# States of the gated recurrence scanned by block, paired reciprocals, and a low part taken from PSUM

**Trace summary.** One profiled execution on the slowest core, in us unless ns is written; L12 is line 12 of the kernel. 1 busy time (PEld: TensorE's weight loads), 2 busy tenths in 40 slices (PEclk: granted clock), 3 DMA queues, 4 the chain that ended last, 5 costly groups with the idle time before them and its releaser, 6 DMA issues. The chain is left out here.

```text
span 1370.0 us, 51284 instructions
## 1 busy us (share of the span) xinstructions
PE 1338.6 (98%) x21228; PEld 899.6 (66%) x21228; DVE 1060.9 (77%) x2716; ACT 797.1 (58%) x2741; POOL 825.6 (60%) x707
## 2 busy tenths in 40 slices
PE   8999999999999999999999999999999999989998
PEld 6556666666666666666666666666666645766776
DVE  5756878787878787878787878787767788999662
ACT  4388475656666666666666666666656634334342
POOL 3155665656556565756565656565646757878673
PEclk9999999999999999999999999999999999999999
DMA  9681141414131413131323222321215354778673
GB/s 371 244 295 37 26 71 26 72 26 72 26 72 26 72 31 67 33 64 35 62 41 57 41 56 41 56 39 27 45 22 101 93 110 121 259 218 287 207 264 123
DMA packets 304297, 134.75 MB, mean 98 GB/s; under 512 B 273073, under 2 KB 275249, under 8 KB 300866
## 3 DMA queue, kind: packets, MB, share of 16 engines
q1 hardware_dynamic: 303600, 131.10, 37.2%
q10 hardware_dynamic: 466, 0.38, 0.1%
HBM read 80.07 MB, written 51.38 MB: 96 GB/s over the span
## 5 line engine op out<-in xcount | busy, mean ns | idle before, releaser
L815 ACT ACTIVATE hs<-pre 128x64 f16<-128x64 f32 x512 | 131.2, 256 | 388.6 <-DVE pre L1611 382.3
L1418 DVE RECIPROCAL gates<-gates 128x64 f32<-128x64 f32 x480 | 244.8, 531 | 0.0
L1625 DVE TENSOR_TENSOR hs<-konst,hs 128x64 f16<-128x64 f32 x512 | 114.7, 224 | 118.5 <-ACT konst L816 118.4
L529 PEld LDWEIGHTS aux<-hs,scanS 128*128 128x128 f16 x4096 | 138.3, 96 | 69.6 <-ACT hs L815 6.5
L529 PEld LDWEIGHTS recb<-hs,scanS 128*128 128x128 f16 x4080 | 137.9, 96 | 69.7 <-ACT hs L815 6.5
L1128 POOL TENSOR_SCALAR hbuf<-hbuf,sup 128x512 f32<-128x512 f32 (+2 forms) x61 | 94.0, 1542 | 131.5 <-ACT hbuf L820 131.5
L529 PE MATMUL aux<-hs,scanS 128*128 128x16 f16 x4096 | 140.4, 169 | 3.9 <-ACT konst L816 1.9
L529 PE MATMUL recb<-hs,scanS 128*128 128x16 f16 x4080 | 139.9, 169 | 1.4 <-ACT hs L815 1.2
L540 PE MATMUL aux<-hs,scanS 128*128 128x32 f16 x4096 | 141.1, 176 | 0.0
L540 PE MATMUL recb<-hs,scanS 128*128 128x32 f16 x4080 | 140.6, 176 | 0.0
L1136 POOL TENSOR_TENSOR gates<-gates 128x512 f32<-128x512 f32 x60 | 76.2, 1269 | 87.9 <-DVE gates L1418 87.9
(11 more groups left out here) (285 smaller groups left out, 3562.8 us busy)
## 6 DMA issues: line engine op xcount, KB each, us to landing
xt<-in_x SPq DMA_DIRECT2D x64, 256.0 KB, 3.9
out<-scanS SPq DMA_DIRECT2D x63, 256.0 KB, 3.0
n_d<-nst SPq DMA_DIRECT2D x60, 256.0 KB, 3.1
x_d<-xt SPq DMA_DIRECT2D x60, 256.0 KB, 4.3
xt<-x_d SPq DMA_DIRECT2D x28, 512.0 KB, 5.7
stage<-in_w SPq DMA_DIRECT2D x11, 1024.0 KB, 7.3
xw<-n_d SPq DMA_DIRECT2D x14, 512.0 KB, 6.0
late<-n_d SPq DMA_DIRECT2D x14, 512.0 KB, 6.3
```

The source lines that it names most:

```text
L529: nc.tensor.matmul(sums[t % 2][:, m, 0, :], wh_lo[:, k, m * P:(m + 1) * P], hs[:, k, 0, :], start=False, stop=False, skip_group_check=True)
L815: nc.scalar.activation(hs[:, :, 0, :], pre[t % 2][:], ACT.Tanh, scale=unscale).then_inc(s_h, 1)
L1418: nc.vector.reciprocal(piece, piece).then_inc(s_r, n)
L1625: nc.vector.tensor_tensor(hs[:, :, 1, :], hps, hs[:, :, 0, :], ALU.subtract).then_inc(s_hs, 1)
```

**Timings so far.**

- time, median of 3: 1369.32 us (1368.58 to 1373.5)
- the profiled execution's own time / span: 1371.97 / 1370.0 us
- TensorE busy: 1338.6 us (98%)
- VectorE busy: 1060.9 us (77%)
- ScalarE busy: 797.1 us (58%)
- GpSimd busy: 825.6 us (60%)
- mean granted TensorE clock: 0.989

**Computes.**

```python
# x: (16, 512, 512): batch B, token T, channel D; cond: (16, 512)
x = x + _L0(x, cond)        # x * (1 + sigmoid(silu(cond W1) W2)): a gate per batch and channel
x = x + _L1(x, cond)        # h_t = tanh(x_t Wx + b + h_(t-1) Wh), 512 steps one after the other
x = x + _L2(x, cond)        # gated cumulative sum, below
x = x + _L3(x, cond)        # x (base + A_b B_b^T), rank 8, A_b and B_b made from cond

def _L2(x, h0):
    f = sigmoid(x Wf + bf);  i = sigmoid(x Wi + bi);  gate_sum = f + i + EPS
    forget_norm, input_norm = f / gate_sum, i / gate_sum
    new_info = input_norm * (x Wh + bh)
    log_ret = log(forget_norm + EPS)
    log_cumprod = cumsum(log_ret, axis=1)
    padded = concatenate([zeros, log_cumprod])
    # weight of token s = product of the shares of s and of ALL later tokens, whatever t is
    scaling = exp(log_cumprod[:, -1:] - padded[:, :-1])
    return cumsum(scaling * new_info, axis=1) + exp(log_cumprod) * h0
```

**Change tried.** In the recurrence the state is now scanned within the block (`sweep`, with the state of the block before carried in), and the in-block suffix multiplies the scanned state. So in a batch only a multiplication by the later blocks' product is left, on VectorE, in place of GpSimd's multiplication and VectorE's 512-token scan. Columns of the gate sum are multiplied in pairs (`pair`), the product of 256 columns is inverted in 4 pieces, and GpSimd gets the two inverses by two more multiplications. ScalarE makes a shifted copy of the shares for the sweep. The low part of the rank-8 result is made by VectorE from PSUM; ScalarE's copy of it to SBUF falls away. Tables are laid out anew, x2 of chunk 0 is stored a block later, and the matmuls that only keep TensorE at work go from 3 to 4 a step where they stand.

```diff
-PIECES = 8
-PW = TOK // PIECES
+PIECES = 4
+PAIRED = TOK // 2
+PW = PAIRED // PIECES
...
-DVE_LATE = {0: [("r", 3, 7), ("a", 1)], 1: [("n", 2)], 2: [("p", 1, 0)], 3: [("n", 3)], 4: [("p", 1, 1)], 5: [("p", 2, 0)], 6: [("p", 2, 1)],
...
+DVE_LATE = {0: [("n", 2)], 1: [("v", 2, 0), ("n", 3)], 2: [("v", 2, 1), ("v", 3, 0)], 3: [("v", 3, 1)], 4: [("p", 1, 0)], 5: [("p", 1, 1)],
...
+            23: [("s", 2), ("b", 2)], 24: [("r", 2, 0), ("r", 2, 1)], 25: [("r", 2, 2), ("r", 2, 3)], 26: [("x1", 3), ("n", 1)],
+            27: [("v", 1, 0), ("v", 1, 1)], 28: [("s", 3)], 29: [("r", 3, 0), ("r", 3, 1)], 30: [("r", 3, 2), ("r", 3, 3)], 31: [("p", 0, 1)]}
...
-                            keep_clock_wide(3)
+                            keep_clock_wide(4)
...
                 nc.scalar.activation(gst[:, m, :, 1:SEG], fbuf[:, m % 2, :].rearrange("p (b t) -> p b t", t=TS), ACT.Copy, bias=EPS2).then_inc(s_g, 1)
+                act.wait_ge(s_g, C * b + m + 1)
+                nc.scalar.copy(rbuf[:, m % 2, :].rearrange("p (b t) -> p b t", t=TS), gst[:, m, :, 0:TS]).then_inc(s_gp, 1)
...
                 nc.scalar.copy(ysh[b % 2], yp[b % 2]).then_inc(s_yh, 1)
-                if b >= 2:
-                    act.wait_ge(s_yl, b - 1)
-                nc.scalar.copy(yf[b % 2], yp[b % 2]).then_inc(s_yf, 1)
...
             def shares(b, m):
                 pool.wait_ge(s_r, PIECES * (C * b + m + 1))
-                nc.gpsimd.tensor_tensor(ibuf[:, m % 2, :], ibuf[:, m % 2, :], rbuf[:, m % 2, :], ALU.mult).then_inc(s_in, 1)
-                nc.gpsimd.tensor_tensor(fbuf[:, m % 2, :], fbuf[:, m % 2, :], rbuf[:, m % 2, :], ALU.mult).then_inc(s_fr, 1)
...
+                for e in range(2):
+                    nc.gpsimd.tensor_tensor(shared[:, e * PAIRED:(e + 1) * PAIRED], paired[m % 2],
+                                            rbuf[:, m % 2, (1 - e) * PAIRED:(2 - e) * PAIRED], ALU.mult).then_inc(s_rr, 1)
+                pool.wait_ge(s_rr, 2 * (C * b + m + 1))
+                nc.gpsimd.tensor_tensor(ibuf[:, m % 2, :], ibuf[:, m % 2, :], shared, ALU.mult).then_inc(s_in, 1)
+                nc.gpsimd.tensor_tensor(fbuf[:, m % 2, :], fbuf[:, m % 2, :], shared, ALU.mult).then_inc(s_fr, 1)
+
+            def carry_out(b, m):
+                pool.wait_ge(s_V, 2 * (C * b + m + 1))
+                nc.gpsimd.tensor_tensor(carried[:, m, :], nst[:, m, :].rearrange("p (b t) -> p b t", t=TS)[:, :, TS - 1],
+                                        gst[:, m, :, TS], ALU.mult).then_inc(s_cr, 1)
...
-            def times_n(k):
...
-                nc.gpsimd.tensor_tensor(part, part, left[:, m, b, 0:blocks].unsqueeze(2).to_broadcast([P, blocks, TS]), ALU.mult).then_inc(s_u, 1)
...
-            def y_low(b):
...
-                nc.gpsimd.tensor_tensor(ysl[b % 2], yf[b % 2], ysh[b % 2].bitcast(F32), ALU.subtract).then_inc(s_yl, 1)
...
+            def pair(b, m):
+                dve.wait_ge(s_gs, C * b + m + 1)
+                nc.vector.tensor_tensor(paired[m % 2], rbuf[:, m % 2, 0:PAIRED], rbuf[:, m % 2, PAIRED:TOK], ALU.mult).then_inc(s_pp, 1)
...
+            def carry_in(b, m):
...
+                nc.vector.scalar_tensor_tensor(first, carried[:, m, :], ratio[:, b:b + 1], first, ALU.mult, ALU.add).then_inc(s_ci, 1)
+
+            def sweep(b, m, h):
...
+                cols = slice(h * PAIRED, (h + 1) * PAIRED)
+                nc.vector.tensor_tensor_scan(nst[:, m, cols], rbuf[:, m % 2, cols], bank[GROUPS.index(("c", m)) % C][:, cols],
+                                             0.0, ALU.mult, ALU.add).then_inc(s_V, 1)
...
+            def later_blocks(b, first, end):
+                dve.wait_ge(s_F, rank(end - 1, next(h for h in range(3) if b < group[h].stop)))
+                nc.vector.tensor_copy(ahead[b % 2][:, first:end, :], left[:, first:end, b, :]).then_inc(s_lf, 1)
...
             def hidden(k):
...
-                nc.vector.tensor_tensor_scan(total, konst[:], nin[b % 2][:, m, :], 0.0, ALU.mult, ALU.add).then_inc(s_H, 1)
...
+                by_block, total = (s.rearrange("p (q t) -> p q t", t=TS) for s in (nin[b % 2][:, m, :], aux[:]))
+                nc.vector.tensor_tensor(total, by_block, ahead[b % 2][:, m, :].unsqueeze(2).to_broadcast([P, NBLK, TS]), ALU.mult).then_inc(s_H, 1)
                 loaded(dve, "x", k)
                 dve.wait_ge(s_H, k + 1)
-                nc.vector.tensor_tensor(xin[b % 2][:, m, :], xin[b % 2][:, m, :], total, ALU.add).then_inc(s_x3, 1)
+                nc.vector.tensor_tensor(xin[b % 2][:, m, :], xin[b % 2][:, m, :], aux[:], ALU.add).then_inc(s_x3, 1)
+
+            def y_low(b):
...
+                nc.vector.tensor_tensor(ysl[b % 2], yp[b % 2], ysh[b % 2].bitcast(F32), ALU.subtract).then_inc(s_yl, 1)
...
             def last_info(m, h):
...
+                nc.vector.tensor_tensor(info, cand[:, m, side[h]], ilast[m][:, side[h]], ALU.mult).then_inc(s_n, 1)
...
+                nc.vector.tensor_tensor_scan(nst[:, m, side[h]], rlast[m][:, side[h]], info, 0.0, ALU.mult, ALU.add).then_inc(s_V, 1)
...
-            decays(last - 1, 1, 1)
+            decays(last - 1, 1)
+            suffix(last - 1, 2, 0)
+            suffix(last - 1, 2, 1)
+            suffix(last - 1, 2, 2)
+            suffix(last - 1, 2, 3)
```

More of the change, by code:

```diff
@@ L257, in build @@
         d_x, d_n, d_X = ([sem(f"r_d_{s}{m}") for m in range(C)] for s in ("x", "n", "X"))
-        s_S, s_t, s_vs, s_F = (sem("u_" + s) for s in "s_S s_t s_vs s_F".split())
+        s_S, s_t, s_vs, s_F, s_pp, s_rr, s_ci, s_V, s_cr, s_gp = (sem("u_" + s) for s in "s_S s_t s_vs s_F s_pp s_rr s_ci s_V s_cr s_gp".split())
         l_z = sem("l_z")
@@ L393, in leftovers @@
             def leftovers(b):
+                spill_X(b, 0)
+                if b + XT < NBLK:
+                    load_x(b + XT, 0)
                 spill_n(b, 1)
@@ L434, in _ @@
                         sp.dma_start(xs_d[:, n], src).then_inc(d_xs, 16)
-                within(j - 1)
+                spill_n(j - 1, 0)
             last = NBLK - 1
@@ L715, in last_free @@
                 before, chunk = GROUPS[3 * C + n] if n < C else LAST_GROUPS[n - C]
-                read = s_fs if n >= C and before == "f" else emptied(before)
-                pe.wait_ge(read, C * (b - 1 if n < C else b) + chunk + 1)
+                if n >= C and before == "f":
+                    pe.wait_ge(s_fs, C * b + chunk + 1)
+                else:
+                    pe.wait_ge(*emptied(before, C * (b - 1 if n < C else b) + chunk + 1))
             def last_high(n):
@@ L882, in forget_half @@
                                      ACT.Copy, bias=EPS2).then_inc(s_g, 1)
+                act.wait_ge(s_in, final(m, h))
+                act.wait_ge(s_g, final(m, h))
+                nc.scalar.copy(rlast[m][:, side[h]].rearrange("p (b t) -> p b t", t=TS), gst[:, m, group[h], 0:TS]).then_inc(s_gp, 1)
             def total_half(m, h):
                 act.wait_ge(s_S, scanned(m, h))
-                nc.scalar.activation(left[:, m, group[h], last - 1], sfx[:, m % 2, group[h], 1], ACT.Copy, scale=sup[:, C - 1:C]).then_inc(s_t, 1)
+                nc.scalar.activation(left[:, m, group[h], last - 1], suffix_of(m, h)[:, :, 1], ACT.Copy, scale=sup[:, C - 1:C]).then_inc(s_t, 1)
             def weight_up(n):
@@ L993, in _ @@
                     ends = TOTALS if j + 1 < NBLK else TOTALS_LAST
-                    if t in ends and j - (1 if t > 20 else 2) >= 1:
-                        total_share(j - (1 if t > 20 else 2), ends[t])
+                    if t in ends and j - ends[t][0] >= 1:
+                        total_share(j - ends[t][0], ends[t][1])
             def last_n(m):
-                act.wait_ge(s_n, final(m, 0))
+                act.wait_ge(s_vs, final(m, 0))
                 if m == 0:
@@ L1180, in _, with low @@
                 weight_low(n)
+            def low(j, m):
+                if j + 2 < NBLK:
+                    x1_low(j + 2, m)
             for j in range(1, NBLK):
-                if j >= 2:
-                    shares(j - 2, 3)
                 for m in range(C):
                     x2_low(j - 1, m)
-                    if j >= 2 and m == 1:
-                        suffix_share(j - 2, 1)
+                    if j >= 2 and m >= 2:
+                        carry_out(j - 2, m)
                 if j == 1:
@@ L1191, in _ @@
                 if j >= 2:
+                    add_P(j - 2, 0)
+                    suffix_share(j - 2, 1)
                     add_P(j - 2, 1)
@@ L1208, in _ @@
                         weight_low(n)
-                low(0)
+                low(j, 0)
+                shares(j - 1, 0)
+                if j >= 2:
+                    suffix_share(j - 2, 3)
                 add_h(j, 1)
-                shares(j - 1, 0)
-                low(1)
                 shares(j - 1, 1)
-                low(2)
+                low(j, 1)
+                low(j, 2)
+                carry_out(j - 1, 0)
                 add_h(j, 2)
-                low(3)
                 shares(j - 1, 2)
```

(106 more changed lines are left out.)

171 lines of the change are left out of this document (81 added, 90 removed), and 8 rows, old and new, of the table DVE_LATE.

**Estimate beforehand.** TensorE was taken to bound the recurrence, and VectorE to be 95% busy in the early batches. Terms -9 + 3 + 2 + 1 = -3 us, with perhaps 2 us more gained, gave 1364 us, between 1353 and 1376.

**Effect.** New time over old: 1.022, so slower.

The changed kernel takes 1401.34 us (median, 1398.32 to 1402.56) against 1370.5 us for the kernel before: a ratio of 1.022, 95% interval 1.0193 to 1.0247. The whole interval lies above 1: it is slower, and the time lies outside the range of 1353 to 1376 us.

The account below looks back on a forecast made before the run.

Parts of the forecast that it names:

- in the recurrence TensorE is the bound, VectorE is off the path as long as no step overruns, and 2 us are enough for steps that do: Recurrence, 75 to 1096 us: TensorE busy 1016.9 of 1021 us, so no time won; 2 us lost to overrunning steps.
- two scans and a carry at 1.6 us: Recurrence: VectorE's pieces get lumpier, with two scans and a carry behind one step taking 1.6 us.
- the added filler matmuls cost 1 us: Added matmuls that only keep TensorE at work: an estimated loss of 1 us.
- of 3.5 us of added VectorE work ahead of the first batch, 3 us reach TensorE: Before the first batch: added sweeps, carries, suffix scans and decay, less savings, add 3.5 us on VectorE; TensorE loses 3.
- the batches give back 9 us, and GpSimd's freer queue and a clock that holds 2 us more: Batches: shorter VectorE work recovers 9 of 10.6 us; earlier low parts and a later clock held at 0.99 perhaps 2 more.
- The rival named: State 0.3 us late in two steps of 14 blocks, first batch 5 us late: 1377 us; slower by over 0.5%: chance 0.15.
- the product takes 689 ns as forecast: Batches: a VectorE product replacing each scan of 1.225 us should take 0.689 us, saving 2.1 us a batch.
- the 0.35 us that I had put in: Recurrence, VectorE: the added pair product for each chunk of a block was taken to cost about 0.35 us.

**Why the prediction was wrong.**

**The main cause: places in the in-order queues, not work.** The change put its instructions in steps and places where an engine waits with urgent work behind it. With every instruction kept and only places changed (the gate sum of chunk 3, two scans, GpSimd's suffix product, the load of the rank-8 factor and three of GpSimd's places at the end) the kernel took 1376.56 us instead of 1401.34, against about 1370 before: 24.8 of the 31 us (by the ratios, each against the kernel before timed beside it, 22 of 30).

**The step: in the recurrence TensorE is the bound, VectorE is off the path as long as no step overruns, and 2 us are enough for steps that do.** The condition was right and the size was the step that failed. Blocks 1 to 14 lost 9.6 us, 0.64 each in most. I listed the lumps of work by step and priced two scans and a carry at 1.6 us (1.49 measured), but never compared the step of a consumer with that of its producer: VectorE's gate sum was moved from step 29 to 28, where ScalarE makes the gate, and VectorE idled 0.88 us in each block with the next step's sum behind it. Step 28 took 2.81 us for 2.095. Nor did I follow GpSimd, whose multiplications for the shares went from 2.54 us to about 4 us a chunk at the block's end. When only the gate sum, the pair product and the reciprocals behind it were moved a step later, step 28 was mended but the time rose to 1453.23 us, as ScalarE then waited 2.3 and 1.8 us a block for GpSimd and the granted clock fell to one half for 3.4 us of each block. With all these places changed a block took 67.06 us again, so the added work itself fits the blocks and costs nothing there.

**The last block was not in the sum at all**, but for a microsecond of fillers. It lost 12.3 us. A load that TensorE needs in step 2 stood in SyncE's queue behind a store whose source GpSimd now finishes a block boundary later; issuing it a block earlier, alone, gave 5.4 us and shortened the block by 6.0. I had read the diff of that queue as a store moved, not as a load delayed. Step 14 was 2.2 us longer by a wait of ScalarE for GpSimd's addition to the base matrix, which stood behind the shares; without it, steps 16 and 17 took 1.05 us of that back. With all places changed the block took 65.3 us, so 10.4 of the 12.3 us were order; the other 1.9 stay open.

**The step: the added filler matmuls cost 1 us.** They cost nothing that the runs show: with three in place of four the kernel took 1400.7 us, and steps that hold them took the same 1.92 to 2.68 us. The term was mis-sized by its one microsecond.

**The step: of 3.5 us of added VectorE work ahead of the first batch, 3 us reach TensorE.** The first output came 9.4 us late. 5.5 us of it was again order, which the sum had at nothing: GpSimd's low part of chunk 0 stood behind a product that waits for the sweep of chunk 2, and the last hidden states behind a carry; changing three of GpSimd's places gave 5.2 us of time. The other 3.9 us is VectorE's work, and was right in kind and near in size: with those places changed, leaving out the last block's sweeps and carries took the first output back to the 55.5 us of the kernel before.

**The step: the batches give back 9 us, and GpSimd's freer queue and a clock that holds 2 us more.** Together they gave 3.7. The mechanism was right: the product takes 689 ns as forecast, and VectorE's share in the early batches fell from 95% to 66%. But the gain was mis-sized. Behind VectorE stood other limits: TensorE waited for ScalarE's output copies (1.2 and 0.6 us), for VectorE's sums ahead of rank-8 products (4.3 us in place of 7.6, most of it near 1235 us, while VectorE worked on the last block's remaining parts), and its clock was at one half from 1171 to 1181 us (0.50), behind the idle stretch, and again near 1236 to 1243 us (0.54); the kernel before had two such stretches in its batches (0.50 from 1201.3 to 1208.1 and from 1259.3 to 1266.1 us). GpSimd was freer in the batches, but the low part that starts them came later, by its place in the queue. Leaving out the sweeps took 3.4 us more from the batches. How much of the rest is clock and how much is waits was not isolated.

**The rival named, lumps that delay the state by 0.3 us in two steps of each block and a first batch 5 us late, 1377 us,** had the blocks nearly right in size (0.6 us each, 0.64 measured), though what delayed the state was mostly the wait for a gate. It had 5 us where the first output came 9.4 us late, nothing for the last block's 12.3, and it was set on top of a gain in the batches of which only 3.7 us came.

**What to carry to other kernels.**

When a change re-lays tables of in-order queues, write for each moved item its producer's step beside its own, and ask what urgent item stands behind it; a piece that waits is as costly as a piece that works, and sums of busy time show neither. Follow each store that moves to the loads behind it in the same queue, and look at the first and the last pass of a loop by themselves, as here the last block alone lost more (12.3 us) than the fourteen before it (9.6). Where the chain between two engines has no slack, as at the end of each block here, moving one item later can cost far more than the wait it removes: go for a place that leaves the last output time as it was.

**What the runs showed of the hardware.**

The pair product on VectorE reads two tiles in SBUF. Over its 60 instances the same 256 columns took 414, 451 and 1645 ns (least, median, most), while the reciprocals of 64 columns beside it took 488 to 545 ns; the mean of 589 ns from 216 to 1100 us was well above the 0.35 us that I had put in. The rows of GpSimd tell the two kinds apart. 30 of the 60 took 414 to 419 ns: at their start GpSimd was idle or in a product with a scalar (line 1147). The other 30, 483 to 1645 ns, all started while GpSimd was in an instruction with two tensor inputs, and every one ended 0.28 or 0.29 us after that instruction's end, whatever its length. The longest:

```profile
1112.92 1.50 POOL L1149 TENSOR_TENSOR xt<-xt,hbuf 128x512 f32<-128x512 f32 x1
```
```profile
1113.07 1.65 DVE L1420 TENSOR_TENSOR stage<-gates 128x256 f32<-128x256 f32 x1
```

The same split stands in the traces with the gate sum a step later (30 up to 417 ns, 30 longer, each ending 0.28 or 0.29 us after GpSimd's instruction) and with all orders changed (32 and 28). So in these traces the product's length hangs on how much is left of GpSimd's instruction when it starts; no run moved GpSimd's instruction alone to show it. The Trainium skill, "GPSIMD Engine Reference", section "Specifications", says that GpSimd shares its SBUF interfaces with VectorE and contends with VectorE's instructions that have two inputs in SBUF; these rows agree with it. With all places changed, blocks took 67.06 us though single pair products still took up to 1207 ns, so these waits cost the blocks nothing there.

The granted clock fell to one half at each of the three long stretches without TensorE work: it was 0.51 from 1058 to 1065 us around the wait of 5.8 us, 0.60 from 1131 to 1138 us around and behind the wait of 5.6 us, and 0.50 from 1171 to 1181 us around the wait of 10.3 us, so that the first batch products stood 0.43 us apart instead of 0.23. It fell also behind shorter ones: 0.54 from 1236 to 1243 us, behind waits of 1.45 and 2.31 us, and 0.51 for 3.4 us of every block in the run with the gate sum a step later, behind waits of 1.0 and 1.8 us.
